# TensorE's order in the first attention: the products with the values ahead of the sine projections

## What was changed

In units 0 and 1 of every step, PE's list has `before_values` (the products of the unit before with the values) ahead of the wait for the bank and of the sine projection, and no longer behind them. Instructions, tiles and semaphores are the same.

```diff
                         project(cos_kind, g + 2)
                     after_score(g, par, u)
+                    before_values(g, par, u)
                     if not is_last(g, 2):
                         pe.wait_ge(side_taken, taken_count(g, sin_slot))
                         project(sin_kind, g + 2)
-                    before_values(g, par, u)
                 turn(g, 2)
```

## The program it belongs to

```python
q, k, v = (to_heads(t) for t in jnp.split(x @ w_qkv.T, 3, axis=-1))   # 16 heads of 64
fenc = fourier @ w_fproj.T + b_fproj
q = q * cos + rotate_half(q) * sin + fenc
k = k * cos + rotate_half(k) * sin + fenc
dots = jnp.einsum('bhid,bhjd->bhij', q, k) * scale
attn = jax.nn.softmax(dots, axis=-1)
out = jnp.einsum('bhij,bhjd->bhid', attn, v)
out = out.transpose(0, 2, 1, 3).reshape(b, n, INNER)
return out @ w_out.T + b_out
```

## The kernel as it stood

| | |
|---|---|
| median of 3 runs | 1633.41 us |
| profiled execution | 1633.2 us |
| its span | 1631.4 us |
| busy: PE | 1335.9 us (82%) |
| busy: DVE | 1400.1 us (86%) |
| busy: ACT | 1161.1 us (71%) |
| busy: POOL | 972.2 us (60%) |

### Profiler output for the unedited kernel

How to read it: one execution, slowest core, us unless ns; L and a number is a source line. 1 busy time by engine, 2 the same in 40 slices (tenths; PEclk the granted TensorE clock), 3 DMA queues, 4 the chain that set the end, 5 groups by cost and what they waited for, 6 DMA issues and landing times. The chain is left out here.

```text
span 1631.4 us, 45744 instructions
## 1 busy us (share of the span) xinstructions
PE 1335.9 (82%) x16074; PEld 916.2 (56%) x16074; DVE 1400.1 (86%) x2660; ACT 1161.1 (71%) x2306; POOL 972.2 (60%) x804
## 2 busy tenths in 40 slices
PE   1389999999999999999999999956477777767655
PEld 0156666666666666666666666634244555545533
DVE  6678889889899899899899899979689878898688
ACT  2278888888888888888888888835267766677544
POOL 4367677677677677677677677347544423344066
PEclk9999999999999999999999999978578867788778
DMA  5000000000000000000000000000000000000001
GB/s 206 0 1 1 0 0 0 0 0 0 0 0 0 0 0 0 0 0 0 0 0 0 0 0 0 2 1 1 0 1 1 2 2 1 1 2 1 2 14 39
DMA packets 5424, 11.35 MB, mean 7 GB/s; under 512 B 1392, under 2 KB 2640, under 8 KB 5104
## 3 DMA queue, kind: packets, MB, share of 16 engines
q1 hardware_dynamic: 5072, 8.38, 1.4%
q10 hardware_dynamic: 288, 2.10, 0.4%
HBM read 8.38 MB, written 2.10 MB: 6 GB/s over the span
## 5 line engine op out<-in xcount | busy, mean ns | idle before, releaser
L596 ACT ACTIVATE ah_pt_hi<-ah_pt 128x512 f16<-128x512 f32 x512 | 279.1, 601 | 81.1 <-PE ah_pt L478 81.1
L693 DVE TENSOR_TENSOR ah_pt_lo<-ah_pt,ah_pt_hi 128x512 f16<-128x512 f32 x512 | 327.7, 681 | 9.8 <-ACT ah_pt_hi L596 9.7
L589 ACT ACTIVATE ah_probs<-ah_scores,ah_neg_max 128x512 f32<-128x512 f32 x512 | 326.5, 701 | 0.9 <-DVE ah_neg_max L687 0.7
L687 DVE TENSOR_REDUCE ah_neg_max<-ah_scores 128x2 f32<-128x1024 f32 x256 | 311.1, 1216 | 0.0
L478 PE MATMUL ah_pt<-m_ident,ah_probs 128*128 128x128 f32 x2048 | 273.4, 276 | 2.6 <-ACT ah_probs L589 2.6
L437 POOL TENSOR_TENSOR ah_rot_lo<-ah_cos_part,ah_rot_hi 128x512 f16<-128x512 f32 x126 | 145.4, 1154 | 150.2 <-ACT ah_rot_hi L606 150.2
L478 PEld LDWEIGHTS ah_pt<-m_ident,ah_probs 128*128 128x128 f32 x2048 | 223.7, 141 | 4.2 <-ACT ah_probs L589 3.1
L425 POOL TENSOR_TENSOR ah_sin_part<-ah_sin_part,aw_sin 128x512 f32<-128x512 f32 x126 | 160.0, 1270 | 109.8 <-ACT ah_sin_part L601 109.8
L490 PE MATMUL ah_pv<-ah_v_hi,ah_pt_hi 128*128 128x65 f16 x2048 | 212.5, 194 | 1.8 <-DVE ah_heads_out L700 1.5
L490 PEld LDWEIGHTS ah_pv<-ah_v_hi,ah_pt_hi 128*128 128x128 f16 x2048 | 186.8, 97 | 45.7 <-issue 28.3
L491 PE MATMUL ah_pv<-ah_v_lo,ah_pt_hi 128*128 128x64 f16 x2048 | 211.9, 192 | 0.0
(11 more groups left out here) (230 smaller groups left out, 3656.7 us busy)
## 6 DMA issues: line engine op xcount, KB each, us to landing
p_w_raw<-in_w_a SPq DMA_DIRECT2D x1, 2560.0 KB, 12.9
out_x<-m_x_all SPq DMA_DIRECT2D x8, 256.0 KB, 2.0
m_x_all<-in_x ACTq DMA_DIRECT2D x1, 1792.0 KB, 8.8
aw_cos<-in_cos SPq DMA_DIRECT2D x2, 256.0 KB, 12.8
aw_sin<-in_sin SPq DMA_DIRECT2D x2, 256.0 KB, 13.1
p_wo_raw<-in_wo_a SPq DMA_DIRECT2D x1, 512.0 KB, 13.9
m_x_all<-in_x ACTq DMA_DIRECT2D x1, 256.0 KB, 4.0
p_w_raw<-in_w SPq DMA_DIRECT2D x1, 256.0 KB, 14.1
```

The lines of the kernel that those rows point to most:

```text
L589: act.activation(probs[:, u % 2, t, :], scores[:, u % 2, t, :], ACT.Exp, bias=neg_max[:, u % 2, t:t + 1]).then_inc(exp_ready, 1)
L596: act.activation(pt_hi[:, u % 2, h, :, :], pt[:, h, :, :], ACT.Copy).then_inc(pt_hi_ready[h], 1)
L687: dve.tensor_reduce(neg_max[:, u % 2, :], scores[:, u % 2, :, :], AX.X, ALU.max, negate=True).then_inc(max_ready, 1)
L693: dve.tensor_tensor(pt_lo[:, u % 2, h, :, :], pt[:, h, :, :], pt_hi[:, u % 2, h, :, :], ALU.subtract).then_inc(pt_split[h], 1)
```

## Measured

About level: a run takes 0.48% less time than it did.

The kernel takes 1623.7 us (median of 9 runs, 1621.2 to 1628.1), beside 1630.9 us before on the same chips: a ratio of 0.9952, with a 95% interval of 0.9941 to 0.9963. The change gains 7.2 us. The profiled execution has a span of 1621.1 us. A gain of about 36 us was forecast.

The account below looks back on a forecast made before the run. VectorE was taken to set the pace in the first attention; 0.55 + 0.16 gave at most 0.7 us a step, taken as 0.6 for returning waits on ScalarE's copies, so 36 us over some 61 steps: 1597 us, range 1583 to 1622.

Parts of the forecast that it names:

- the mechanism of the first unit: Unit 0, TensorE: products with the values (0.73 us) fill the 0.70 us idle ahead of the sine projection; turning about 0.7 us earlier.
- VectorE sets the pace: First attention, 100 to 1000 us: VectorE busy 804.5 of 900 us, idling about 1.6 us in each step of about 15.3.
- The keys' projection comes earlier, 0.55 us a step: Unit 0: the key projection starts some 0.6 us earlier, so VectorE's 0.55 us wait at 509.68 goes.
- Unit 1 gives the 0.16 us wait for the probabilities' high parts: Unit 1: the same exchange brings the turning forward; most of VectorE's 0.16 us a step wait for turned probabilities' high part goes.
- the gap of unit 0: Unit 0: TensorE stands idle 0.70 us ahead of the sine projection until VectorE has taken the query bank.
- The way to the other side: Both units: products hold the sine projection back 0.2 us, bank hand-over becomes longest chain, about 1650 us; slower by over 0.3%: 0.07.

## Review

### Why the prediction was wrong

The direction was right and the mechanism of the first unit too; the size was not. Forecast was a gain of 36 us, measured were 7.2 us (ratio 0.9952, interval 0.9941 to 0.9963).

- **VectorE sets the pace: it held as far as the runs can tell.** VectorE idles least, 1.0 to 2.0 us a step in all fourteen kernels that were traced (ScalarE 2.1 to 3.1), and the time moved with its waits. TensorE's busy share was no sign of a bound: with 895.4 of 900 us busy the changed kernel has steps of 15.13 us, and with the same 895.6 us a variant with constant addresses in the value projection has 14.57.
- **The keys' projection comes earlier, 0.55 us a step: mostly right.** VectorE's wait for it fell from 33.1 to 8.8 us in some 59 steps, 0.41 us a step. The sine projection of the queries started without a gap behind the moved products, as forecast.
- **Unit 1 gives the 0.16 us wait for the probabilities' high parts: right for that wait, and wrong as a sum.** That wait fell from 9.4 to 0.4 us. This is the step that failed: the prediction settled unit 1 with "the same exchange brings the turning forward too". It took the gap of unit 0 for granted there and didn't follow the bank that the projections share to its next user. Unit 1 had hardly a gap: before the change the sine projection of the keys started 0.15 us after the bank was free, and after it 0.69 us. What comes behind that projection is ScalarE's copy and then the projection of the values. The exchange takes the products (0.7 us) out from between the two. Before, the copy ended 0.83 us ahead of the value projection's first matmul; with the exchange TensorE gets there as the copy ends.
- **The main cause of the missing gain** is that the value projection then runs into its own register operations. Its 12 matmuls have addresses that depend on the loop, computed on TensorE's sequencer behind the wait for the copy. With 0.83 us of lead they are hidden, and the block takes 0.77 us. After the change it takes 1.19 us, and its first matmul starts 0.25 us behind the copy's end (medians of some 60 steps). That is 1.44 us from the copy's end to the scores. With constant addresses, where these operations are left out, it is 0.84 us. By these operations the scores come 0.60 us later, and VectorE's maxima wait 0.58 us a step for the scores, 34.5 us in all. That is as much as was won at the keys (24.3 us) and the high parts (9.0 us) together. With the shorter wait for the copy of the turned heads (20.1 to 16.1 us) VectorE's waits in this stretch fell by only 2.5 us; the rest of the measured 7.2 us is not assigned.

The evidence is a pair of differences. With constant addresses, and so without those operations, the changed kernel took 1594.6 us, 29 us less than with them and close to the 1597 that had been forecast; the kernel before took 1632.7 us, no change (0.9999), and the kernel with the exchange in unit 0 alone 1607.0 us, beside 1606.2 with loop-dependent addresses. The operations cost time only where the copy ends late. Undoing the exchange in unit 1 alone gave 1606.2 us, and doing it alone cost 19 us (1651.9 us). Splitting it, with one head's products on each side of the sine projection, brought the lead to 0.48 us, the block to 0.96 us in the median and the kernel to 1601.9 us.

The way to the other side that the prediction named, the products overrunning the gap and holding the sine projection back, was half of what happened: in unit 1 the sine projection did start later, by some 0.5 us. But the lateness by itself cost nothing on balance. The kernel with constant addresses has the same order and no wait for the scores, and it was 12 us faster than the one with constant addresses and the exchange in unit 0 alone (1594.6 and 1607.0 us).

What stays open is whether the head start that suffices lies nearer 0.5 or 0.8 us, and why a register operation with no wait of its own in the source stays behind a small matmul that stands behind the wait. Such a matmul between the wait and the projection left the time at 1626.1 us, and the first register operation at 509.4 us, just behind the copy's end at 509.36.

### What to carry to other kernels

When work is moved ahead of a hand-over in an in-order list, follow the buffer through every later user and not only the next one, and ask what each of them has behind its wait. Here a block of short matmuls with loop-dependent addresses needed its wait to be over well before TensorE reached it (0.83 us was enough, 0.48 was not); the work that stands between the producer and that wait is what gives the lead, and moving it away takes the lead too. Where one exchange stands in a loop over two places, time the two apart: here one was worth 26 us and the other cost 18 of it.

### What the runs showed of the hardware that wasn't expected

- Register operations on TensorE's sequencer did not pass an unmet wait, whether they stood right behind it in the source (first one at 508.3 us, copy's end at 508.28) or behind a small matmul that stood behind it (509.4 and 509.36). Which instruction carries the wait the trace does not show.
- Behind such a late wait, 12 matmuls of 128 columns with loop-dependent addresses took 1.19 us in the median, and with constant addresses or an early wait 0.76 to 0.77. With constant addresses the first matmul started 0.07 us after the copy's end, and with register operations 0.25 us after it in the median. The longest register operation of the block took 150 ns, the median one 46.
- A TensorE that is busy for 895 of 900 us by the trace still let the same work be done in steps almost 4% shorter (15.13 and 14.57 us), so its busy share was no measure of what it could still take.
